# Softmax shifts carried in an unused row of the fp32 score products, and a new order of TensorE's groups within a quad of heads

## The chip, the cores and the metric

The kernel runs on one core of a Trainium2 chip. The metric is the time of one execution on the device in microseconds (us), the median of three runs. TensorE (PE in the profile) multiplies, VectorE (DVE), ScalarE (ACT) and GpSimd (POOL) work on elements, and SyncE (SP) issues transfers. Each engine works through its own list of instructions in order; they wait for each other on semaphores.

## What is computed

The program is a stack of eight layers over x [8, 256, 128] in float32. Three of them are attention with 16 heads of 8 dimensions, and these are what the change touches:

```python
# layer 1, attention: keys and values from the context, a mask, and group_prob times the probabilities
# layer 1, feed-forward: for each of 8 experts an attention of its own, times a gate per token
q = (x @ qw.T + qb_).reshape(B, S, H, Dh).transpose(0, 2, 1, 3)      # H = 16, Dh = 8, S = 256
k = (x @ kw.T + kb_).reshape(B, S, H, Dh).transpose(0, 2, 1, 3)
v = (x @ vw.T + vb_).reshape(B, S, H, Dh).transpose(0, 2, 1, 3)
scores = jnp.einsum('bhqd,bhkd->bhqk', q, k) * scale
p = jax.nn.softmax(scores, axis=-1)
o = jnp.einsum('bhqk,bhkd->bhqd', p, v)
o = o.transpose(0, 2, 1, 3).reshape(B, S, E) @ ow.T + ob_
acc = acc + o * g[..., None]
# layer 3, feed-forward: q and k rotated by position, a causal mask
```

## The kernel before

**Units and quads.** The three layers share one scheme. A unit is one batch element (in the experts, one batch element of one expert): there are 8 masked units, 64 expert units and 8 rotary units. A unit's 16 heads lie by rows: 128 rows are four strips of 32 rows, and each strip holds four heads of 8 rows. A quad k takes one head of each strip, so a unit has four quads (`ORDER = (0, 2, 1, 3)` gives the head of a strip that quad k takes). The four products of a quad use four strips of the PE array at once.

**What a quad does.** First a bf16 copy of the scores is made with queries on the partitions (`score_pair`, into the PSUM tensor PAIR of two banks, one for each head of a pair), and VectorE takes the negated maximum of each row from it (L614 in the experts, into `negM`). PE turns these maxima for two quads at a time (L493 for quads 2 and 3, L516 for quads 0 and 1) into MISC, and VectorE copies them to `shift` (L619). Then come the exact scores, with keys on the partitions, into the four banks of ST: 8 fp32 products (L468; the profile lists 16 records), and 8 bf16 products of `row_of` with `shift` that add the shift (L472); masks are added by products with the identity (L478). ScalarE takes the exponential from ST in two instructions of two banks each (L580). The values come from 8 fp32 products by halves t = 0, 1 (`value_half`, L446), which give the outputs and, through a column of ones, the denominators.

The bf16 queries and keys and the fp32 ones are written by POOL: `head_mask` keeps of the queries only the rows of one head, for each of the four heads of a strip in turn (L734 and L717, [128 x 1024] each), and the keys are copied (L735 and L718).

**Software pipeline.** `unit_pe` for unit u does the exact scores and values of unit u, the bf16 scores of unit u + 1, the projections of unit u + 2, and the end of unit u - 1. Small results share the one bank MISC in a fixed order: turned maxima (L493), turned outputs (L504), query and key projection (L540), turned maxima (L516), turned normalized outputs (L558), output projection (L521), value projection (L567). VectorE normalizes the outputs (reciprocal L633, scaling by the gate L638, product L643), adds them to x (L660) and takes the values out (L690); ScalarE takes queries and keys out with their bias (L588, L589) and the turned outputs (L597). In the rotary stage VectorE does the rotation instead (L674 to L677).

The order within a quad k is written out by hand: exact scores of quad k; first pair of the bf16 scores of quad k; the first half of the values of quad k - 1; the MISC group; the second half of the values; the second pair of the bf16 scores; and further MISC groups (L540 in quad 1, L558 in quad 2, L567 in quad 3). In the experts a head's products wait only until the head two before it has had its maximum taken, since that frees the bank:

```python
rows, n = strip(2 * half + i), 16 * v + 4 * k + 2 * half + i
if some(n - 1):
    pe.wait_ge(done["ex_max_taken"], n - 1)
```

With masks a pair waits until both banks are free. The exact scores of quad k wait for both exponentials of quad k - 1, as ST exists once. In the masked stage POOL (L710) and VectorE (L651) also multiply each exponential by group_prob, two heads each, and VectorE builds masks (L680, L683).

Of the kernel before, what the change touches and what calls it, by code (L numbers as in the profile page):

```python
# [17 lines left out]
ACT = mybir.ActivationFunctionType  # L18
# [3 lines left out]
NT = S // P  # L22
# [27 lines left out]
ORDER = (0, 2, 1, 3)  # L50

# [9 lines left out]
class Stream:  # L61

# [15 lines left out]
def program(nc, x_in, ctx_in, gp_in, mask_in, maskT_in, weights_in, consts_in, causal_in, sel_in, experts_in, out):  # L78
# [4 lines left out]
    with scope:  # L83
# [49 lines left out]
        qm = [qk[:, 4 * i:4 * i + 4, :] for i in range(2)]  # L133
        qm_bf = [qk_bf[:, 4 * i:4 * i + 4, :] for i in range(2)]
        kf_all = sb("kf", [P, 2, S])
        kf_bf_all = sb("kf_bf", [P, 2, S], BF16)
        kf = [kf_all[:, i, :] for i in range(2)]
# [257 lines left out]
        def unit_pe(pe, A, u):  # L395
            ep, own, nx, n2 = A.at(u)

            def score_pair(k, half):

                v = u + 1  # L400
# [53 lines left out]
            for k in range(4):  # L454
                if own:
# [25 lines left out]
                if nx:  # L481
                    score_pair(k, 0)
                valued = own if k > 0 else ep
                earlier = (k - 1, u) if k > 0 else (3, u - 1)
                if valued:
                    value_half(earlier[0], 0, earlier[1])
                if own and k == 0:
                    pe.wait_ge(done["ex_max_taken"], 16 * u + 16)
                    pe.wait_ge(done["ex_v_taken"], u + 2 if nx else u + 1)
                    if u >= 2:  # L490
                        pe.wait_ge(done["ex_added"], u - 1)
# [3 lines left out]
                if ep and k == 1:  # L495
                    pe.wait_ge(done["ex_o_copied"], 2 * u)
                    pe.wait_ge(done["ex_shift_ready"], 2 * u + 2 if own else 2 * u)
                    if A.turned and n2:
                        pe.wait_ge(done["rope_ready"], u + 3)
# [6 lines left out]
                if nx and k == 2:  # L506
                    pe.wait_ge(done["ex_max_taken"], 16 * (u + 1) + 8)
                    if n2:
                        pe.wait_ge(done["ex_qk_taken"], u + 3)
                    elif ep:  # L510
                        pe.wait_ge(done["ex_normed"], u)
# [6 lines left out]
                if ep and k == 3:  # L518
                    pe.wait_ge(done["ex_onT_ready"], u)
                    for t in range(NT):  # L520
                        mm = pe.matmul(MISC[:, t * P:(t + 1) * P], onT[:, t * P:(t + 1) * P], A.wo(u - 1), start=True, stop=True)  # L521
                    mm.then_inc(done["ex_projected"], 1)
                if valued:
                    value_half(earlier[0], 1, earlier[1])
                if nx:
                    score_pair(k, 1)
                if n2 and k == 1:
                    if A.gate is not None:
                        pe.wait_ge(done["expert_loaded"], ((u + 2) // B + 1) * 16)
                    if ep:  # L530
                        pe.wait_ge(done["ex_normed"], u)
                    elif own:
                        pe.wait_ge(done["ex_shift_ready"], 2 * u + 2)
                    if A.turned:
                        pe.wait_ge(done["rope_ready"], u + 3)
                    if some(u + 2):
                        pe.wait_ge(done["ex_v_taken"], u + 2)
                    pe.wait_ge(done["ln_yT"], A.batch(u + 2) // 2 + 1)
                    for a, (weight, data) in enumerate(A.qk(u + 2)[2:4] if A.turned else A.qk(u + 2)):
                        mm = pe.matmul(MISC[:, a * S:(a + 1) * S], weight, data, start=True, stop=True)  # L540
                    mm.then_inc(done["ex_qk_projected"], 1)
                if n2 and k == 0 and A.turned:
                    pe.wait_ge(done["ln_yT"], (u + 2) // 2 + 1)
                    if own:
                        pe.wait_ge(done["ex_shift_ready"], 2 * u + 2)
                    if u >= 2:
                        pe.wait_ge(done["ex_added"], u - 1)
                    if u >= -1:
                        pe.wait_ge(done["ex_v_taken"], u + 2)
                    for a, (weight, data) in enumerate(A.qk(u + 2)[0:2]):  # L550
                        mm = pe.matmul(MISC[:, a * S:(a + 1) * S], weight, data, start=True, stop=True)
                    mm.then_inc(done["ex_q_projected"], 1)
                if ep and k == 2:
                    pe.wait_ge(done["ex_normed"], u)
                    if nx:
                        pe.wait_ge(done["ex_shift_ready"], 2 * u + 3)
                    for t in range(NT):
                        mm = pe.transpose(MISC[:, t * P:(t + 1) * P], acc[:, t, :], ident)  # L558
# [1651 lines left out]
```

## Time and profile before

| | us |
|---|---|
| median of 3 runs | 2847.22 |
| lowest and highest | 2841.61 and 2853.22 |
| profiled execution | 2845.98 |
| its span, first to last instruction | 2844.2 |
| PE busy | 2468.9 (87%) |
| DVE busy | 1707.5 (60%) |
| ACT busy | 1145.0 (40%) |
| POOL busy | 794.1 (28%) |

The span is one profiled execution, so it stands 1.8 us below its own execution time. An engine's busy time is the union of its instructions. A matmul's end is modelled, so the distance between two starts says more than the duration given. Of the span, the masked units lie at about 745 to 966 us, the expert units at about 1026 to 2100, and the rotary units at about 2440 to 2595. The clock that a row of a stretch gives is the granted TensorE clock, as a share of 2.4 GHz.

### The profile page before, as it was taken

How to read it: one execution, taken by the hardware profiler on the slowest of the kernel's cores; microseconds unless marked ns; L12 is line 12 of the kernel's file. 1: busy time of each engine (PE TensorE's matmuls, PEld its weight loads, DVE VectorE, ACT ScalarE, POOL GpSimd, SP SyncE). 2: the span in 40 equal slices, each digit the busy share in tenths (PEclk: the TensorE clock that was granted, in tenths of full speed). 3: DMA queues.
4: the chain of work that ended last, by engine and by line, in shares of the span. 5: the costliest groups of instructions: out<-in, count | busy, mean ns of one | idle time of the engine just before them, and what ended most of it. 6: DMA issues, size and time to landing. Idle time of an engine off the chain costs nothing.

```text
span 2844.2 us, 63568 instructions
## 1 busy us (share of the span) xinstructions
PE 2468.9 (87%) x26662; PEld 1600.4 (56%) x26662; DVE 1707.5 (60%) x4127; ACT 1145.0 (40%) x1655; POOL 794.1 (28%) x772
## 2 busy tenths in 40 slices
PE   5766998986899679999999999999978775998999
PEld 4644676775455445555555555555545454565776
DVE  3695544443677567777777777777745555663111
ACT  3034223222233235555555555555534323234333
POOL 0235222223555333333333333333311001220000
PEclk8578899998899779999999999999989887898999
DMA  3035112222100000000000000000000001000000
GB/s 122 1 108 189 52 61 78 58 66 57 32 26 29 4 1 5 2 5 2 5 2 5 2 5 2 5 2 5 2 1 2 1 1 60 2 2 1 1 8 8
DMA packets 71545, 72.22 MB, mean 25 GB/s; under 512 B 51040, under 2 KB 64480, under 8 KB 68832
## 3 DMA queue, kind: packets, MB, share of 16 engines
q1 hardware_dynamic: 68944, 66.36, 7.3%
q8 instruction: 215, 3.52, 0.5%
q10 hardware_dynamic: 2320, 1.79, 0.2%
q14 instruction: 66, 0.54, 0.1%
HBM read 43.90 MB, written 24.25 MB: 24 GB/s over the span
## 4 chain that ended last, share of the span: by engine, by line
PE 73%; DVE 11%; issue 6%; POOL 4%; ACT 3%; DMA 1%; POOLq 0%; SPq 0%; DVEq 0%; PEldq 0%; ACTq 0%; another core or an unknown queue 0%
PE turned L468 12%; PE values L446 11%; PE pair L411 6%; PE pair L1445 4%; PE turned L1427 4%; PE misc L540 3%; PE turned L472 2%; PE values L790 2%; PE misc L567 2%; PE turned L773 2%; PE misc L521 2%; PE turned L478 2%; PE misc L504 2%; PE pair L427 1%; PE misc L838 1%
## 5 line engine op out<-in xcount | busy, mean ns | idle before, releaser
L614 DVE TENSOR_REDUCE negM<-pair 128x2 bf16<-128x512 f32 x1152 | 745.5, 692 | 316.2 <-PE pair L411 245.6
L580 ACT ACTIVATE PX<-turned 128x1024 f32<-128x1024 f32 (+1 forms) x640 | 606.7, 1000 | 541.0 <-PE turned L472 324.3
L468 PE MATMUL turned<-qk,kf 32*128 32x256 f32 (+1 forms) x5120 | 362.5, 397 | 8.3 <-ACT PX L580 3.2
L446 PE MATMUL values<-PX,values_of_heads 128*32 128x256 f32 (+1 forms) x4608 | 359.6, 385 | 0.3 <-ACT PX L580 0.3
L734 POOL TENSOR_TENSOR qk_bf<-mix,head_mask 128x1024 bf16<-128x1024 f32 x80 | 151.6, 1895 | 492.8 <-ACT mix L589 424.7
L468 PEld LDWEIGHTS turned<-qk,kf 32*128 32x128 f32 x5120 | 236.3, 185 | 84.2 <-issue 45.7
L411 PE MATMUL pair<-kf_bf,qk_bf 32*128 32x256 bf16 x2048 | 227.1, 272 | 7.8 <-DVE negM L614 6.2
L717 POOL TENSOR_TENSOR qk<-mix,head_mask 128x1024 f32<-128x1024 f32 x80 | 154.1, 1927 | 120.6 <-PE turned L472 107.5
L411 PEld LDWEIGHTS pair<-kf_bf,qk_bf 32*128 32x128 bf16 x2048 | 96.4, 93 | 127.6 <-DVE negM L614 65.5
L886 DVE TENSOR_REDUCE negM<-pair 128x2 bf16<-128x512 f32 x128 | 82.8, 692 | 117.9 <-PE pair L760 117.9
L2073 DVE SCALAR_TENSOR_TENSOR V64s<-pair,gates_all,V64s 128x128 f32<-128x128 f32 x128 | 36.0, 344 | 183.3 <-PE pair L1445 183.3
L446 PEld LDWEIGHTS values<-PX,values_of_heads 128*32 128x32 f32 x4608 | 91.4, 108 | 94.1 <-issue 65.4
L1620 ACT ACTIVATE PX<-turned,W 128x512 f32<-128x512 f32 x128 | 87.5, 687 | 139.1 <-PE turned L1427 135.8
L724 POOL TENSOR_TENSOR values_of_heads<-mix,C 128x128 f32<-128x128 f32 x160 | 61.7, 406 | 267.1 <-PE values L446 232.9
L472 PE MATMUL turned<-shift,row_of 32*128 32x256 bf16 (+1 forms) x2560 | 127.8, 266 | 0.0
L1445 PEld LDWEIGHTS pair<-late,PX 128*128 128x128 f32 x1024 | 118.5, 192 | 11.1 <-issue 10.5
L1640 POOL TENSOR_SCALAR rstd<-mv 128x16 f32<-128x16 f32 (+1 forms) x19 | 4.8, 251 | 416.8 <-DVE mv L1760 304.1
L1445 PE MATMUL pair<-late,PX 128*128 128x128 f32 x1024 | 119.8, 275 | 0.0
L1157 PE MATMUL turned<-C,mix 128*128 128x128 f32 x144 | 35.4, 419 | 94.2 <-DVE mix L1765 94.2
L1427 PE MATMUL turned<-on,late 128*128 128x512 f32 x256 | 116.8, 600 | 0.0
L859 ACT ACTIVATE PX<-turned 128x1024 f32<-128x1024 f32 x64 | 65.5, 1024 | 96.8 <-PE turned L777 96.8
L612 DVE TENSOR_REDUCE negM<-pair 128x1 bf16<-128x128 f32 (+1 forms) x256 | 73.8, 353 | 47.8 <-PE pair L427 47.8
(449 smaller groups left out, 4266.0 us busy)
## 6 DMA issues: line engine op xcount, KB each, us to landing
values_of_heads<-relay_on SPq DMA_DIRECT2D x16, 576.0 KB, 4.1
relay_mixed<-mix SPq DMA_DIRECT2D x8, 640.0 KB, 3.0
PX<-relay_mixed SPq DMA_DIRECT2D x8, 640.0 KB, 4.7
relay_on<-late SPq DMA_DIRECT2D x4, 1152.0 KB, 5.2
relay_on<-mix SPq DMA_DIRECT2D x4, 1152.0 KB, 5.2
relay_v<-V64s SPq DMA_DIRECT2D x4, 1040.0 KB, 6.1
relay_v<-late SPq DMA_DIRECT2D x4, 1040.0 KB, 5.9
V64s<-relay_v SPq DMA_DIRECT2D x4, 1040.0 KB, 7.5
```

The source lines that it names most:

```text
L411: mm = pe.matmul(PAIR[:, i, t * S:(t + 1) * S], qm_bf[v % 2][rows, ORDER[k], t * P:(t + 1) * P], kf_bf[v % 2][rows, :], start=True, stop=True)
L446: mm = pe.matmul(outs[r], V8[:, v % 2, t, 4 * r + ORDER[k], :], source[:, t * S:(t + 1) * S - q0], start=first, stop=last and not A.gp is ...
L468: pe.matmul(outs[t][r], kf[u % 2][strip(r), t * P:(t + 1) * P], qm[u % 2][strip(r), ORDER[k], first[t]:S], start=t == 0, stop=False)
L472: mm = pe.matmul(outs[t][r], row_of[strip(r), ORDER[k], :], shift[strip(r), k // 2, first[t]:S], start=False, stop=A.masks is None and t = ...
L540: mm = pe.matmul(MISC[:, a * S:(a + 1) * S], weight, data, start=True, stop=True)
L580: act.activation(PX[:, slot:slot + 2, 0:cols], ST[half][:, :, 0:cols], ACT.Exp, scale=8 ** -0.5).then_inc(done["ex_exped"], 1)
L614: ins = dve.tensor_reduce(M, PAIR[:, i, :].rearrange("p (t s) -> p t s", t=NT), X_AXIS, ALU.max, negate=True)
L717: pool.tensor_tensor(qm[v % 2], F[:, 0, :].unsqueeze(1).broadcast_to([P, 4, S]), head_mask[:, :].unsqueeze(2).broadcast_to([P, 4, S]), ALU ...
L734: pool.tensor_tensor(qm_bf[v % 2], F[:, 0, :].unsqueeze(1).broadcast_to([P, 4, S]), head_mask[:, :].unsqueeze(2).broadcast_to([P, 4, S]), ...
L1427: pe.matmul(bank[f], w("l3f_w1")[:, (i % E * 4 + f) * P:(i % E * 4 + f + 1) * P], yT_all[:, i // E * 512:(i // E + 1) * 512], start=True, ...
L1445: mm = pe.matmul(bank[4 + k % 2][:, t * P:(t + 1) * P], PX[:, k % 2 * 4 + f, t * P:(t + 1) * P], w("l3f_w2")[:, (k % E * 4 + f) * D:(k % E ...
L1620: act.activation(PX[:, i % 2 * 4 + f, :], bank[f], ACT.Gelu, bias=w("l3f_b1")[:, i % E * 4 + f:i % E * 4 + f + 1]).then_inc(done["l3f_gelu ...
```

## The change

The shift is no longer added by products of its own. In a strip, head a's products use only the 8 rows of head a, so the other rows are free. `SHIFT_ROW = (8, 16, 24, 0)` names for each head a row of another head. The roles of queries and keys are exchanged: now the keys are masked by head (`km`, four variants), with a one in the row SHIFT_ROW[a]; the queries (`qs`) are kept for all heads, in two variants, one for quads 0 and 1 and one for quads 2 and 3, whose shift rows are cleared by `keep`. The maxima are written to the columns SHIFT_ROW of `negM`, and VectorE adds the turned maxima into `qs`, where it copied them to `shift`.

```diff
-                            pe.matmul(outs[t][r], kf[u % 2][strip(r), t * P:(t + 1) * P], qm[u % 2][strip(r), ORDER[k], first[t]:S],
-                                      start=t == 0, stop=False)
-                    for t in range(NT):
-                        for r in range(4):
-                            mm = pe.matmul(outs[t][r], row_of[strip(r), ORDER[k], :], shift[strip(r), k // 2, first[t]:S],
-                                           start=False, stop=A.masks is None and t == NT - 1)
+                            mm = pe.matmul(outs[t][r], km[u % 2][strip(r), ORDER[k], t * P:(t + 1) * P], qs[u % 2][strip(r), k // 2, first[t]:S],
+                                           start=t == 0, stop=A.masks is None and t == NT - 1)
```
```diff
+            def take_shift(half, v):
+                dve.wait_ge(done["ex_max_turned"], 2 * v + half + 1)
+                dve.wait_ge(done["ex_masked"], v + 1)
+                Q = qs[v % 2][:, half, :]
+                dve.tensor_tensor(Q, Q, MISC[:, :].bitcast(BF16)[:, 0:S], ALU.add).then_inc(done["ex_shift_ready"], 1)
```
```diff
-                pool.tensor_tensor(qm[v % 2], F[:, 0, :].unsqueeze(1).broadcast_to([P, 4, S]), head_mask[:, :].unsqueeze(2).broadcast_to([P, 4, S]), ALU.mult)
-                pool.tensor_tensor(kf[v % 2], F[:, 1, :], one[:, 0:1].broadcast_to([P, S]), ALU.mult).then_inc(done["ex_masked"], 1)
+                for a in range(2):
+                    pool.tensor_scalar(qs[v % 2][:, a, :], F[:, 0, :], keep[:, a:a + 1], None, ALU.mult)
+                for a in range(4):
+                    ins = pool.tensor_scalar(km[v % 2][:, a, :], F[:, 1, :], head_mask[:, a:a + 1], setup_sum[:, SHIFT_ROW[a]:SHIFT_ROW[a] + 1], ALU.mult, ALU.add)
+                ins.then_inc(done["ex_masked"], 1)
```

The order of PE within quad k is written anew: the second pair of the quad before, the exact scores of quad k, the first pair of quad k, the products that use the whole array and come from MISC's list (in the rotary stage the first projection in quad 0; L540's in quad 1, L558's in quad 2, L521's in quad 3), then both halves of the values of quad k - 1, then the turns (L493's in quad 0, L504's in quad 1, L516's in quad 2, and L567's projection in quad 3):

```diff
             for k in range(4):
+                if k == 0 and own:
+                    score_pair(u, 3, 1)
+                elif k > 0 and nx:
+                    score_pair(u + 1, k - 1, 1)
...
+                if k > 0 and own:
+                    value_half(k - 1, 0, u)
+                    value_half(k - 1, 1, u)
```

So L540's group now stands ahead of L504's in MISC's order. L504's waits for the copies of queries and keys (`ex_qk_taken`); L540's no longer waits for the normalization. ScalarE's two exponentials of a quad are `exps(0)` and `exps(1)`; in quad 1 the copies of queries and keys and in quad 2 the copy of the turned outputs now stand between them:

```diff
+                    exps(0)
                 if n2 and k == 1 and not A.turned:
                     act.wait_ge(done["ex_qk_projected"], u + 3)
...
+                if ep and k == 2:
+                    act.wait_ge(done["ex_on_turned"], u)
+                    act.activation(onT[:, :], MISC[:, 0:S], ACT.Copy).then_inc(done["ex_onT_ready"], 1)
+                if own:
+                    exps(1)
```

VectorE's order follows: `max_head` takes one head where `max_pair` took two. A quad begins with the maxima of heads 2 and 3 of the quad before and goes on with heads 0 and 1 of its own; in quad 3 head 1's maximum comes after the addition to x.

```diff
+            for k in range(4):
+                if k == 0 and own:
+                    max_head(u, 3, 2)
+                    max_head(u, 3, 3)
+                elif k > 0 and nx:
+                    max_head(u + 1, k - 1, 2)
+                    max_head(u + 1, k - 1, 3)
+                if nx:
+                    max_head(u + 1, k, 0)
+                    if k < 3:
+                        max_head(u + 1, k, 1)
...
+                if nx and k == 3:
+                    max_head(u + 1, 3, 1)
```

## Rows read from the trace of the kernel before

**Rows 1.** Stretches: us, busy us of PE, PEld, DVE, ACT, POOL; clock, DMA.

```profile
330.00:740.00 410.00, 348.41 (x3384) 268.67 (x3386) 184.87 (x421) 107.68 (x152) 120.17 (x139) 0.91 0.23 67
740.00:980.00 240.00, 211.91 (x2619) 122.27 (x2615) 177.89 (x310) 76.03 (x101) 128.80 (x101) 0.97 0.07 21
1300.00:1600.00 300.00, 288.71 (x3862) 165.38 (x3866) 224.63 (x470) 171.57 (x234) 102.30 (x108) 1.00 0.01 3
```

**Rows 2.** Timeline (start, length, engine, line, operation): first score products, masked and experts.

```profile
826.52 1.15 PE L468 MATMUL turned<-qk,kf 32*128 32x256 f32 x16
...
856.51 1.15 PE L468 MATMUL turned<-qk,kf 32*128 32x256 f32 x16
...
1399.76 1.15 PE L468 MATMUL turned<-qk,kf 32*128 32x256 f32 x16
...
1416.40 1.15 PE L468 MATMUL turned<-qk,kf 32*128 32x256 f32 x16
```

**Rows 3.** The page's chain that ended last, by engine.

```profile
PE 73%; DVE 11%; issue 6%; POOL 4%; ACT 3%; DMA 1%; POOLq 0%; SPq 0%; DVEq 0%; PEldq 0%; ACTq 0%; another core or an unknown queue 0%
```

**Rows 4.** Timeline of one expert unit.

```profile
1400.72 0.40 PE L472 MATMUL turned<-shift,row_of 32*128 32x256 bf16 x8
...
1400.94 0.38 PE L411 MATMUL pair<-kf_bf,qk_bf 32*128 32x256 bf16 x4
1401.16 1.94 ACT L580 ACTIVATE PX<-turned 128x1024 f32<-128x1024 f32 x2 [2.31 <-PE turned L472]
...
1401.25 0.64 PE L446 MATMUL values<-PX,values_of_heads 128*32 128x256 f32 x8
1401.42 1.29 DVE L614 TENSOR_REDUCE negM<-pair 128x2 bf16<-128x512 f32 x2 [0.59 <-PE pair L411]
...
1401.83 0.29 PE L493 MATMUL misc<-ident_bf,negM 128*128 128x128 bf16 x2
...
1402.61 0.55 PE L411 MATMUL pair<-kf_bf,qk_bf 32*128 32x256 bf16 x4
...
1404.40 0.41 PE L411 MATMUL pair<-kf_bf,qk_bf 32*128 32x256 bf16 x4
...
1406.02 0.36 DVE L633 RECIPROCAL rden<-misc 128x16 f32<-128x16 f32 x2
1406.42 0.37 DVE L638 TENSOR_SCALAR rden<-rden,gates_all 128x16 f32<-128x16 f32 x2
...
1407.23 1.29 DVE L614 TENSOR_REDUCE negM<-pair 128x2 bf16<-128x512 f32 x2
...
1407.41 1.10 PE L540 MATMUL misc<-on,expert 128*128 128x256 f32 x4 [0.55 <-issue]
...
1408.55 0.47 ACT L588 ACTIVATE mix<-misc,expert 128x256 f32<-128x256 f32 x1 [1.97 <-PE misc L540]
...
1409.47 1.89 POOL L734 TENSOR_TENSOR qk_bf<-mix,head_mask 128x1024 bf16<-128x1024 f32 x1 [5.86 <-ACT mix L589]
...
1414.97 0.42 DVE L660 TENSOR_TENSOR x_all<-x_all,misc 128x256 f32<-128x256 f32 x1
```

**Rows 5.** Timeline of the masked stage, the gate scaling beside POOL.

```profile
945.55 2.51 POOL L710 TENSOR_TENSOR late<-PX,V64s 128x512 f32<-128x512 f32 x2 [1.51 <-ACT PX L580]
...
946.83 1.39 DVE L638 TENSOR_SCALAR rden<-rden,tanh_gain 128x16 f32<-128x16 f32 x2
```

**Rows 6.** Groups by line and shape, POOL, whole span: count, busy us, mean ns.

```profile
L718 POOL TENSOR_TENSOR kf<-mix,C 128x256 f32<-128x256 f32 x80 | 50.1, 626 | 0.0
...
L1640 POOL TENSOR_SCALAR rstd<-mv 128x16 f32<-128x16 f32 x11 | 2.9, 260 | 320.4 <-DVE mv L1760 304.1 <-DVE mv L1944 16.4
```

**Rows 7.** Timeline of the masked stage, VectorE beside POOL.

```profile
835.58 2.00 DVE L680 TENSOR_SCALAR V64s<-pv 128x512 bf16<-128x512 int32 x1
...
838.79 2.72 DVE L651 TENSOR_TENSOR mix<-PX,V64s 128x512 f32<-128x512 f32 x2
```

**Rows 8.** Timeline of the rotary stage, maxima of one pair.

```profile
2474.31 1.16 DVE L612 TENSOR_REDUCE negM<-pair 128x1 bf16<-128x128 f32 x4 [1.27 <-PE pair L427]
```

More of the change, by code:

```diff
@@ L481, in unit_pe @@
                 if nx:
[L482 to L486, printed above, removed]
+                    score_pair(u + 1, k, 0)
+                if n2 and k == 0 and A.turned:
+                    pe.wait_ge(done["ln_yT"], (u + 2) // 2 + 1)
+                    if u >= 2:
+                        pe.wait_ge(done["ex_added"], u - 1)
+                    if u >= -1:
+                        pe.wait_ge(done["ex_v_taken"], u + 2)
+                    for a, (weight, data) in enumerate(A.qk(u + 2)[0:2]):
+                        mm = pe.matmul(MISC[:, a * S:(a + 1) * S], weight, data, start=True, stop=True)
+                    mm.then_inc(done["ex_q_projected"], 1)
@@ new lines, in unit_pe @@
+                if n2 and k == 1:
+                    if A.gate is not None:
+                        pe.wait_ge(done["expert_loaded"], ((u + 2) // B + 1) * 16)
+                    if own:
+                        pe.wait_ge(done["ex_shift_ready"], 2 * u + 2)
+                    if A.turned:
+                        pe.wait_ge(done["rope_ready"], u + 3)
+                    if u >= 2:
+                        pe.wait_ge(done["ex_added"], u - 1)
+                    if some(u + 2):
+                        pe.wait_ge(done["ex_v_taken"], u + 2)
+                    pe.wait_ge(done["ln_yT"], A.batch(u + 2) // 2 + 1)
+                    for a, (weight, data) in enumerate(A.qk(u + 2)[2:4] if A.turned else A.qk(u + 2)):
+                        mm = pe.matmul(MISC[:, a * S:(a + 1) * S], weight, data, start=True, stop=True)
+                    mm.then_inc(done["ex_qk_projected"], 1)
@@ new lines, in unit_pe @@
+                if ep and k == 2:
+                    pe.wait_ge(done["ex_normed"], u)
+                    for t in range(NT):
+                        mm = pe.transpose(MISC[:, t * P:(t + 1) * P], acc[:, t, :], ident)
+                    mm.then_inc(done["ex_on_turned"], 1)
+                if ep and k == 3:
+                    pe.wait_ge(done["ex_onT_ready"], u)
+                    if nx:
+                        pe.wait_ge(done["ex_shift_ready"], 2 * u + 3)
+                    for t in range(NT):
+                        mm = pe.matmul(MISC[:, t * P:(t + 1) * P], onT[:, t * P:(t + 1) * P], A.wo(u - 1), start=True, stop=True)
+                    mm.then_inc(done["ex_projected"], 1)
@@ L527, in unit_pe @@
[L527 to L558, printed above, removed]
-                    mm.then_inc(done["ex_on_turned"], 1)
                 if n2 and k == 3:
@@ L617, in take_shift @@
-            def take_shift(half, n):
-                dve.wait_ge(done["ex_max_turned"], n)
-                dve.tensor_copy(shift[:, half, :], MISC[:, :].bitcast(BF16)[:, 0:S]).then_inc(done["ex_shift_ready"], 1)
-            for k in range(4):
-                if nx:
-                    max_pair(k, 0)
+                dve.wait_ge(done["ex_scored"], 16 * v + 4 * k + r + 1)
+                M = negM[:, k // 2, :, 32 * r + SHIFT_ROW[ORDER[k]]]
+                i = r % 2
+                if A.turned:
+                    for t in range(NT):
+                        ins = dve.tensor_reduce(M[:, t:t + 1], PAIR[:, i, t * S:t * S + (t + 1) * P], X_AXIS, ALU.max, negate=True)
+                else:
+                    ins = dve.tensor_reduce(M, PAIR[:, i, :].rearrange("p (t s) -> p t s", t=NT), X_AXIS, ALU.max, negate=True)
@@ L1741, in _ @@
             slink(dve.memset(shift[:, :, :], 0.0))
+            dve.wait_ge(setup["setup_dve"], n_setup[0])
+            slink(dve.tensor_scalar(keep[:, :], keep[:, :], -1.0, 1.0, ALU.mult, ALU.add))
             steps = [0]
```

110 lines of the change are left out of this document (50 added, 60 removed).

## The prediction

> **What bounds it now.** I read the stages first. The quad scheme runs in three stretches: 8 masked units, 64 expert units, 8 rotary units. TensorE is busy 212 of 240 us in the window of the masked stage and 289 of 300 us in one of the experts, at a granted clock of 0.97 and 1.00 [rows 1]. Then I measured the period of a unit, from one first score product to the same one a unit later: 826.52 to 856.51 in the masked stage (30.0 us), 1399.76 to 1416.40 in the experts (16.64) [rows 2]. The experts hold 64 × 16.64 = 1065 us, so the forecast is made there.
>
> The chain of waits says who sets that time: 73% of it is PE [rows 3]. Inside a unit PE has one large gap, 0.55 us ahead of the query/key projection (L540), which waits for the normalization, 1.39 us after its first reciprocal at 1406.02. The timeline of the unit gives the price of each step [rows 4]:
> - A quad's 16 score records (T below) hold PE 0.96 us before L472's shift products start (1399.76, 1400.72); those take 0.22.
> - A pair of heads of L411 takes 0.31 us up to the values (1400.94, 1401.25), 0.09 more than the 0.22 that products of this width need. I take 0.22 for the pair and 0.09 for each change of array form, here and elsewhere.
> - Half of the values (V) up to the transpose is 0.58 with one change, so both together 0.49 + 0.49 + 0.09 = 1.07.
> - ScalarE starts its two exps 1.40 us after T's start and needs 1.94 for both, 1.02 of it for the last. The next T waits for both, 0.14 after them.
> - VectorE: the first of a pair's two maxima starts 0.43 to 0.48 us after the pair; two take 1.29, so one lasts 0.69 and the next starts 0.61 later (rounded up). The second head's bank is free 0.43 + 0.61 + 0.69 + 0.05 = 1.78 us after the pair's start.
>
> That last figure decides. Before, pair 0-1 of a quad comes 1.79 us after pair 2-3 of the quad before (1402.61 to 1404.40). It just misses waiting.
>
> **The change, part by part: experts.** I lay the new order out on one clock, 0 at the pair (quad 3, heads 2-3) with which unit u now begins; all prices are of [rows 4] unless another group stands there.
>
> *L472 goes:* 4 × 0.22 = 0.88 us per unit off PE; exps start at T + 1.19, and ScalarE alone allows a T every 1.19 + 1.94 + 0.14 = 3.27. *Fewer changes of array form:* by the code 22 per unit before, 15 after, 7 × 0.09 = 0.6. *The normalization no longer stands ahead of L540:* 0.55. Less some small waits, PE would need about 14.2 us if nothing new held it.
>
> *The pairs stand around T.* Pair 2-3, T, pair 0-1 now follow each other: 0.22 + 0.96 = 1.18 us where VectorE needs 1.78. So each quad's head 1 waits 0.6 us, and all that is queued behind it on PE waits too: projections, values, transposes.
> - Quad 0: T 0.22. VectorE comes from the value copy (0.11, next op 0.35 later): maxima 2 and 3 at 0.46 and 1.07. Head 0 at 1.21, head 1 at 1.82, V 2.13, L493's transpose 3.18, next pair 3.40.
> - Quad 1: T 3.62. VectorE takes the shift at 3.57, now an add that I price as L660's (0.42; it was a copy). Maxima at 3.92 and 4.53, heads at 4.67 and 5.28, L540's products at 5.60, their result at 6.74. ScalarE has had its first exp since 5.83 and waits for it, as L588 and L589 now stand between the exps (each 0.47, 0.37 apart): second exp 7.48 to 8.50. PE: V 6.63, L504's transposes 7.72, next pair 8.31, T held by the exp until 8.64.
> - Quad 2: the normalization starts at 8.43 and takes 1.21 up to the next maximum (1406.02 to 1407.23), if POOL leaves it alone. It does not: POOL's L734, 1.89 us, follows the copies, here 7.66 to 9.55, and L638 is a small op with its operands in SBUF. With POOL idle its two took 0.37; in the masked stage, begun at 946.83 inside POOL's L710 (945.55 to 948.06), they took 1.39 and ended 0.16 after it [rows 5]. Here they end at 9.72 instead of 9.18. So maxima 2 and 3 of quad 1 come at 10.17 and 10.78, heads at 10.92 and 11.53, where PE was ready at 9.61: 1.9 us. Then L558's transpose 11.85, ScalarE's copy 12.33 and only then its second exp, 12.62 to 13.64; PE: V 12.22, L516's 13.27, pair 13.49, T 13.78 by the exp.
> - Quad 3: shift 13.61, maxima 13.96 and 14.57, heads 14.75 and 15.32, L521's 15.64, V 16.28, L567's 17.33, next unit 17.97.
>
> (The Trainium skill, SBUF — State Buffer, "Who interferes with whom", has GpSimd and VectorE lock a shared port pair for a whole instruction. The L638 rows agree; without such a lock the sum would be 17.4.)
>
> So 3.40 + 4.91 + 5.18 + 4.48 = **17.97 against 16.64, +1.33 per unit, +85 us**. Bounds: L638 running free gives 17.4, and with 0.02 less at each of the four waits 17.3 (+42); with POOL's following op (L735, as long as L718, 0.61 [rows 6]) holding the second L638 too, 18.6 (+125).
>
> *POOL.* Two tensor_scalars for the queries and four two-step ones for the keys, 256 columns each, replace L717 (as L734, 1.89) and L718 (0.61). No row has such an op: the nearest below is a 16-column tensor_scalar, 0.26, six of them 1.6 [rows 6]; the nearest above L710's 512 columns, 1.25 each, six of them 7.5 [rows 5]. I take 0.61 as in L718, in columns the nearest: 3.7, 1.2 more. They start after the unit before has its last T, about -2.6, and are first wanted by the shift at 13.6; even 7.5 are hidden. If that cover were gone the 1.2 would come in each unit, 96 us in all. No DMA moves; L540's loads of expert weights are asked for at the same place.
>
> (The Trainium skill, TensorEngine Tiling (Array Packing), "PSUM Bottleneck", says that after tiling the emptying of PSUM may bind. As a rule of throughput it would give VectorE's some 12.4 us a unit, under PE's 14.2, so the time of rival 1. Here the order binds, not the sum.)
>
> **Masked stage.** A masked T is longer (mask products), so the new wait of head 1 does not arise. But quad 1's normalization, its weighting (L651, 2.72 beside POOL) and the mask op L680 (2.00) [rows 7] now all lie ahead of maxima 2-3, for which quad 2's pair 0-1 waits; and pair (3, 2-3) waits for the residual add and one more maximum, 0.6. By the same laying out T to T is 6.0, then 7.6 to 8.9, 8.5 to 10.0, and 9.1: in sum 31.2 to 34.0 against 30.0. I take 32.0, +16 us for 8 units; ends 0 (the idle tenth of PE absorbs it) and +32.
>
> **Rotary stage.** A pair's four maxima take 1.16 [rows 8], less than a pair and the T with its masks need on PE: no wait. Saved: some 0.7 of L472 per unit; given back: two transposes that wait about 0.5 each for the rotation. +2, ends -6 and +8.
>
> **Rest.** Three small set-up ops and two clears of the shift buffer: +1.
>
> **Sum** against the profiled execution of 2846.0 (span 2844.2; the runs' median 2847.2 is 1.2 above): 2846 + 85 + 16 + 2 + 1 = **2950**.
>
> **Rivals.**
> 1. *The waits at head 1 do not come*, as VectorE, busy 225 of 300 us [rows 1], has room to slide. PE alone gives 14.2: 64 × (14.2 - 16.64) = -156, 2690; with half of the 3.8 us of waits 16.1, -35, 2811. For it: 2.0 us of PE work do go. Against: the kernel's own pair at 1402.61 lasts 0.55 instead of the 0.38 of 1400.94 [rows 4], the same wait in small. It decides if a bank is free within 1.2 us of its pair. Chance 0.15.
> 2. *No change:* only quad 2's knot is loose, 17.97 - 1.33 = 16.6, about 2846 + a few. For it: the masked stage's L638 has both short and long cases. Chance 0.07.
> 3. *The clock falls.* PE's waits grow to 3.8 us of a unit. In the heads stage PE was busy 348 of 410 us and the mean clock was 0.91 [rows 1]. With 0.91 in the experts PE's 14.2 grow by 10%, 1.4 × 64 = +90, 3040. Against: the masked stage is busy 88% at 0.97. (The Trainium skill, TensorE: Matmul & The Clock Gate, has the throttled clock as the default and activity releasing it; by that 3040 is possible.) Chance 0.06.
> 4. *POOL's six ops take over 2.5 us each*, then with 3.3 for the rest POOL sets the unit: at 2.6, 18.9, 3010. Chance 0.02.
>
> My forecast has 0.70; its own range is 2885 to 3010 (the ends above: 42 + 0 - 6 and 125 + 32 + 8). To leave out no more than 0.2 I reach down to 2830, over most of the no-change case, and up to 3015. Faster by over 0.5% (14 us, about what a measurement of this kernel can tell): 0.15; within: 0.07; slower: 0.78.
>
> **What would show it.** In the timeline of an expert unit: T to T near 3.4, 5.0, 5.1 and 4.4; L411's pair 0-1 lasting some 0.9 to 1.0 us in every quad, PE held by negM; the two L638 over 0.8 us; ScalarE idle between its exps in quads 1 and 2; L472 gone; granted clock 1.00; POOL's six ops under 4 us. It is wrong if the unit comes out under 17.0: then the pairs did not wait, or L638 ran free and the other prices were too high.

## The result, and the profile after

The changed kernel is slower by 8%: its median is 3077.7 us (four runs, 3073.97 to 3085.51) against 2850.2 (2841.61 to 2859.24), a ratio of 1.080 with a 95% interval of 1.076 to 1.084. The forecast had the direction, but 2950 and even its upper end of 3015 were too low. The profiled execution took 3074.5 us, 228.6 more than the one of before; these two are compared here.

Where the 228.6 lie. A stage is taken from the start of its first record of exact score products to the start of its last one (before, after):

```
us                                  before   after   difference   forecast
masked stage, first to last start    219.9   229.8      +9.9        +16
from it to the experts                81.0    73.1      -7.9          0
experts, first to last start        1057.1  1288.4    +231.3        +85
from them to the rotary stage        341.5   337.4      -4.1          0
rotary stage                         145.2   144.0      -1.2         +2
the rest (ahead and behind)                             +0.6         +1
```

So the experts hold all of it. Two stretches of the changed kernel (us, busy us of PE, PEld, DVE, ACT, POOL, then the granted clock, DMA): the first is in the experts, to set beside the third of [rows 1], the second is the masked stage, to set beside the second of [rows 1].

```profile
1300.00:1600.00 300.00, 266.01 (x2652) 150.95 (x2655) 200.87 (x382) 141.97 (x192) 104.56 (x144) 0.83 0.01 3
740.00:980.00 240.00, 198.34 (x2364) 117.56 (x2364) 161.37 (x271) 74.28 (x99) 135.76 (x124) 0.98 0.07 20
```

The clock in the experts was 1.00 and is 0.83, while TensorE is still shown busy 266 of 300 us. In the masked stage it is 0.98, where it was 0.97. The page's own row of the clock (40 slices, in tenths) and the chain of waits, against [rows 3]:

```profile
PEclk8578999997998788888888888888887989698999
...
PE 61%; DVE 25%; issue 5%; POOL 4%; ACT 2%; DMA 1%; POOLq 0%; SPq 0%; DVEq 0%; PEldq 0%; another core or an unknown queue 0%; ACTq 0%
```

VectorE's share of the chain went from 11 to 25%. The timeline of one expert unit after (start, length, engine, line, operation, idle time before it and what ended it), against [rows 4]. The unit starts at 1500.17 with the pair (quad 3, heads 2-3) and the next one at 1520.65:

```profile
1500.17 0.28 PE L414 MATMUL pair<-kf_bf,qk_bf 32*128 32x256 bf16 x2
...
1501.45 0.90 PE L414 MATMUL pair<-kf_bf,qk_bf 32*128 32x256 bf16 x4
...
1503.50 0.28 PE L414 MATMUL pair<-kf_bf,qk_bf 32*128 32x256 bf16 x2
...
1505.29 0.39 PE L414 MATMUL pair<-kf_bf,qk_bf 32*128 32x256 bf16 x2 [0.21 <-DVE negM L621]
...
1507.50 1.02 ACT L581 ACTIVATE PX<-turned 128x1024 f32<-128x1024 f32 x1
1507.69 1.89 POOL L754 TENSOR_TENSOR qk_bf<-mix,head_mask 128x1024 bf16<-128x1024 f32 x1 [3.40 <-ACT mix L593]
...
1508.43 0.40 PE L414 MATMUL pair<-kf_bf,qk_bf 32*128 32x256 bf16 x4
...
1508.67 1.15 PE L475 MATMUL turned<-qs,qk 32*128 32x256 f32 x16
1508.94 1.24 DVE L669 TENSOR_SCALAR rden<-rden,gates_all 128x16 f32<-128x16 f32 x2
1509.54 0.61 POOL L755 TENSOR_TENSOR kf_bf<-mix,C 128x256 bf16<-128x256 f32 x1
...
1511.37 0.39 PE L414 MATMUL pair<-kf_bf,qk_bf 32*128 32x256 bf16 x2 [1.55 <-DVE negM L621]
...
1513.98 0.61 PE L414 MATMUL pair<-kf_bf,qk_bf 32*128 32x256 bf16 x4
...
1514.20 2.09 PE L475 MATMUL turned<-qs,qk 32*128 32x256 f32 x16
...
1516.49 1.82 POOL L735 TENSOR_SCALAR qs<-mix,keep 128x256 f32<-128x256 f32 x2 [6.34 <-PE turned L475]
...
1518.29 2.16 POOL L737 TENSOR_SCALAR qk<-mix,head_mask,setup_sum 128x256 f32<-128x256 f32 x4
...
1520.65 0.28 PE L414 MATMUL pair<-kf_bf,qk_bf 32*128 32x256 bf16 x2
```

From one pair 2-3 to the next (1500.17, 1503.50, 1508.43, 1513.98, 1520.65) the quads last 3.33, 4.93, 5.55 and 6.67 us; the forecast had 3.40, 4.91, 5.18 and 4.48. The first two quads are as laid out and the third is 0.37 longer. In the last one no wait explains the length: its 16 score records take 2.09 us where the same records took 1.15 at 1508.67. The same unit cut at its quads, in the columns of the stretches above:

```profile
1500.00:1503.40 3.40, 3.24 (x44) 1.67 (x43) 2.93 (x5) 1.92 (x2) 0.00 (x0) 1.00 0.00 0
1503.50:1508.40 4.90, 4.56 (x50) 2.58 (x48) 2.82 (x5) 2.95 (x5) 1.47 (x3) 1.00 0.00 0
1508.40:1514.00 5.60, 3.84 (x47) 1.88 (x48) 4.55 (x10) 2.39 (x5) 1.75 (x2) 0.96 0.02 3
1514.00:1520.60 6.60, 6.60 (x49) 4.22 (x48) 3.44 (x6) 2.27 (x4) 3.96 (x6) 0.51 0.01 2
```

TensorE waits 1.55 us in quad 2, and then runs all of quad 3 at half its rate, 1.2 instead of 2.4 GHz. This repeats in nearly every unit: 20.48 us from one to the next, apart from three units at the start of the stage and the last.

### The profile page after: what moved, and what is told of

It reads as the page before. It is cut to its first block, busy times and chain, and to the rows that moved or that the text cites. A ratio compares the mean times of both kernels' runs of the same rounds, so it can differ in the third digit from the quotient of the medians.

```text
span 3072.7 us, 59002 instructions
## 1 busy us (share of the span) xinstructions
PE 2564.4 (83%) x24102; PEld 1653.7 (54%) x24102; DVE 1779.4 (58%) x4132; ACT 1150.3 (37%) x1655; POOL 915.2 (30%) x1092
## 4 chain that ended last, share of the span: by engine, by line
PE 61%; DVE 25%; issue 5%; POOL 4%; ACT 2%; DMA 1%; POOLq 0%; SPq 0%; DVEq 0%; PEldq 0%; another core or an unknown queue 0%; ACTq 0%
PE values L449 11%; DVE negM L621 8%; PE turned L475 5%; PE pair L414 4%; PE pair L1465 4%; PE turned L1447 4%; PE misc L509 3%; DVE rden L669 3%; PE misc L521 2%; PE misc L572 2%; PE values L810 2%; PE misc L551 2%; PE turned L793 2%; PE pair L430 1%; PE misc L858 1%
## 5 line engine op out<-in xcount | busy, mean ns | idle before, releaser
L581 ACT ACTIVATE PX<-turned 128x1024 f32<-128x1024 f32 (+1 forms) x640 | 622.0, 1000 | 755.6 <-PE turned L475 508.6
L475 PE MATMUL turned<-qs,qk 32*128 32x256 f32 (+1 forms) x5120 | 430.6, 438 | 4.9 <-ACT PX L581 4.7
L414 PE MATMUL pair<-kf_bf,qk_bf 32*128 32x256 bf16 x2048 | 307.5, 306 | 138.6 <-DVE negM L621 127.0
L475 PEld LDWEIGHTS turned<-qs,qk 32*128 32x128 f32 x5120 | 288.2, 211 | 33.6 <-issue 12.8
L735 POOL TENSOR_SCALAR qs<-mix,keep 128x256 f32<-128x256 f32 x160 | 148.5, 937 | 415.2 <-PE turned L475 389.6
L449 PEld LDWEIGHTS values<-PX,values_of_heads 128*32 128x32 f32 x4608 | 131.1, 119 | 134.0 <-issue 90.4
L737 POOL TENSOR_SCALAR qk<-mix,head_mask,setup_sum 128x256 f32<-128x256 f32 x320 | 172.5, 551 | 0.0
L664 DVE RECIPROCAL rden<-misc 128x16 f32<-128x16 f32 x160 | 29.6, 226 | 166.6 <-PE misc L551 166.6
L628 DVE TENSOR_TENSOR qs<-qs,misc 128x256 f32<-128x256 f32 x160 | 67.2, 420 | 97.7 <-PE misc L563 58.1
```

Of the source, the lines that this page charges most:

```text
L414: mm = pe.matmul(PAIR[:, i, t * S:(t + 1) * S], qm_bf[v % 2][rows, ORDER[k], t * P:(t + 1) * P], kf_bf[v % 2][rows, :], start=True, stop=True)
L449: mm = pe.matmul(outs[r], V8[:, v % 2, t, 4 * r + ORDER[k], :], source[:, t * S:(t + 1) * S - q0], start=first, stop=last and not A.gp is ...
L475: mm = pe.matmul(outs[t][r], km[u % 2][strip(r), ORDER[k], t * P:(t + 1) * P], qs[u % 2][strip(r), k // 2, first[t]:S], start=t == 0, stop ...
L581: act.activation(PX[:, slot:slot + 2, 0:cols], ST[half][:, :, 0:cols], ACT.Exp, scale=8 ** -0.5).then_inc(done["ex_exped"], 1)
L735: pool.tensor_scalar(qs[v % 2][:, a, :], F[:, 0, :], keep[:, a:a + 1], None, ALU.mult)
L737: ins = pool.tensor_scalar(km[v % 2][:, a, :], F[:, 1, :], head_mask[:, a:a + 1], setup_sum[:, SHIFT_ROW[a]:SHIFT_ROW[a] + 1], ALU.mult, A ...
```

## The experiments

Two costs were to be told apart. **The order:** pair 2-3, score products and pair 0-1 next to each other, and the maxima queued behind the normalization, make TensorE wait (the forecast's 17.97 us a unit). **The clock:** those waits also make the clock fall, which costs some 2.4 us more. The rival to both was that the new products or POOL's new ops cost the time. All edits are in the expert stage alone, except those of a3 and a4, and what c1 and c2 take over from a3. The ratios are to the kernel before, measured beside each run, with their 95% intervals. The code is shortened.

**a1: the waits filled with work.** The score products of quad 2 are issued twice:

```diff
+for _ in range(2 if A.gate is not None and k == 2 else 1):
     for t in range(NT):
         for r in range(4):
             mm = pe.matmul(outs[t][r], km[...], qs[...], start=t == 0, stop=...)
```

> The changed kernel, but in the experts the 16 score records of quad 2 are issued twice, the second time over the first; the copy runs on TensorE while it would otherwise wait for VectorE's maxima (1.55 us idle in each unit at 1509.8 to 1511.4), so the unit has more work for TensorE and no shorter chain. Theory (the waits let the clock fall, and the half clock in quad 3 costs 2.3 us a unit): the granted clock goes back to 1.00 in the experts, the unit from 20.48 to 18.1 to 18.4 us, the time from 3075 to 2920 to 2945. Rival (VectorE's chain sets the unit, the clock falls beside it and costs nothing): the unit stays at 20.3 to 20.6 whatever the clock does, the time at 3065 to 3085.

Measured: 2944.0 us, ratio 1.036 (1.032 to 1.041). TensorE does 0.96 us more in each unit, and the kernel is 134 us faster than the changed one by the medians, 125 by the ratios. Its stretch in the experts, and the doubled products with the pair behind them:

```profile
1300.00:1600.00 300.00, 274.69 (x3298) 158.87 (x3296) 224.89 (x431) 159.21 (x215) 119.63 (x167) 1.00 0.01 3
...
1507.79 2.01 PE L476 MATMUL turned<-qs,qk 32*128 32x256 f32 x32
1510.48 0.39 PE L414 MATMUL pair<-kf_bf,qk_bf 32*128 32x256 bf16 x2 [0.69 <-DVE negM L622]
```

The clock is 1.00 and the unit 18.10. As the pair still waits 0.69 for the maxima, the doubled products lie wholly in what was a wait, and 18.10 is the length of the new order at full clock. That splits the 3.84 us a unit of the change: 18.10 - 16.64 = 1.46 by the order, 20.48 - 18.10 = 2.38 by the clock.

**a2: VectorE's gate scaling without POOL beside it.** POOL's bf16 writes wait until the normalization is done:

```diff
+if ep and A.gate is not None:
+    pool.wait_ge(done["ex_normed"], u)
 pool.tensor_tensor(qm_bf[v % 2], F[:, 0, :]..., head_mask..., ALU.mult)
```

> The changed kernel, but in the experts POOL writes the bf16 queries and keys of unit u + 2 only after the normalization of unit u, so VectorE's gate scaling (L669, 0.66 us each beside POOL, 0.23 alone) does not meet it. Theory: the scaling falls from 1.24 to 0.37 us for two, TensorE's wait in quad 2 from 1.55 to about 0.7; if that is enough for the clock, the unit is 17.4 to 17.7 and the time 2870 to 2895, otherwise the unit stays near 20 and the time above 3000. Rival (POOL has nothing to do with the scaling's length, the new operands do): L669 stays at 0.6 us each and the time within 0.5%.

Measured: 2892.8 us, ratio 1.017 (1.014 to 1.021), clock 1.00, unit 17.22. The time is as the theory had it, the unit a little under its 17.4 to 17.7.

```profile
1502.40 0.37 DVE L669 TENSOR_SCALAR rden<-rden,gates_all 128x16 f32<-128x16 f32 x2
...
1503.46 1.89 POOL L756 TENSOR_TENSOR qk_bf<-mix,head_mask 128x1024 bf16<-128x1024 f32 x1 [5.70 <-DVE acc L674]
...
1503.96 0.39 PE L414 MATMUL pair<-kf_bf,qk_bf 32*128 32x256 bf16 x2 [0.67 <-DVE negM L621]
```

The two scalings take 0.37 instead of 1.24, the pair's wait falls from 1.55 to 0.67, and the unit, against a1's at the same clock, from 18.10 to 17.22: 0.87 or 0.88 us at each step. The clock came back with it: the hold of 0.87 us on VectorE cost TensorE's rate as well, 0.88 + 2.38 = 3.26 us a unit in all.

**a3 and a4: the two halves of the change.** a3 has the new products (shift row, POOL's ops, the add on VectorE) in the old order of unit_pe and unit_dve; a4 is the changed kernel with the old products, with their 8 shift products a quad, so it has the new order. The two orders of PE for one quad, in short (the lines with a minus are the changed kernel and a4, those with a plus the kernel before and a3):

```diff
-score_pair(u + 1, k - 1, 1); scores(k); score_pair(u + 1, k, 0); products into MISC; value_half(k - 1, 0); value_half(k - 1, 1); turns into MISC
+scores(k); score_pair(k, 0); value_half(k - 1, 0); MISC group; value_half(k - 1, 1); score_pair(k, 1); further MISC groups
```

> The shift in an unused row alone (masked keys, kept queries, no shift products, the shift added by VectorE), with all engines in the order of the kernel before. Theory (all of the loss is in the order): L472's 0.22 us is saved in three of four quads, in quad 0 VectorE's maxima take it back: unit 15.9 to 16.2 instead of 16.64, clock 1.00, time 2800 to 2825, ratio 0.98 to 0.99. Rival (the new operands cost: POOL's ops of 0.92 us, VectorE's add of 0.42 instead of a copy of 0.28): ratio 1.00 or more.

> The new order alone, with the score and shift products of the kernel before. Theory (all of the loss is in the order, by pairs that stand too close and the normalization late): the shift products lengthen the distance from pair 2-3 to pair 0-1 from 1.18 to 1.40 us, so head 1 waits 0.4 instead of 0.6, and the unit is 18.0 to 18.4 at full clock; whether the clock falls here too is open: if it does the unit is 19.5 to 20.5. Time 2930 to 3085, ratio 1.03 to 1.08. Rival (the order is harmless, the new operands cost): ratio 1.01 or less.

Measured: a3 2802.7 us, ratio 0.984 (0.980 to 0.989), unit 16.00; a4 2987.8 us, ratio 1.052 (1.048 to 1.056), 35 of its units 18.07 and 25 near 19.1. Their stretches of the experts (first a3, then a4), a4's masked stage, and a4's wait in quad 2:

```profile
1300.00:1600.00 300.00, 287.26 (x3414) 157.61 (x3410) 239.99 (x490) 178.99 (x245) 133.19 (x186) 1.00 0.01 3
```

```profile
1300.00:1600.00 300.00, 270.88 (x3466) 165.12 (x3468) 221.32 (x422) 154.42 (x211) 90.95 (x96) 0.96 0.01 3
750.00:960.00 210.00, 184.78 (x2169) 108.76 (x2168) 137.01 (x226) 61.66 (x82) 110.47 (x88) 0.92 0.08 23
...
1502.66 0.39 PE L414 MATMUL pair<-kf_bf,qk_bf 32*128 32x256 bf16 x2 [1.33 <-DVE negM L625]
```

The new products alone, in the old order, gain 1.6%; the new order alone costs 5.2%. The rival is out: by themselves neither the new products nor POOL's ops make the kernel slower. a4's clock fell too, in some units only, and also in its masked stage, where a unit took 34.1 us.

The two parts do not add up. Together they would give 0.984 × 1.052 = 1.036, and the changed kernel is at 1.080. At full clock the new products gain nothing in the new order, 18.07 against 18.10 us a unit: the wait in quad 2 is 1.33 with the old products and 1.55 with the new ones, longer by the 0.22 us that the shift products took. The longer wait goes with the half rate in every unit instead of in some, and the experts last 1288.4 instead of 1173.6 us. In the masked stage the new products do gain in the new order, 229.8 instead of 247.4 us.

**b1: only a wait, in the kernel before.** Six more VectorE reductions of two 256-column rows each stand behind the normalization, so nothing but the maxima comes later:

```diff
 ins.then_inc(done["ex_normed"], 1)
+if A.gate is not None:
+    for i in range(6):
+        dve.tensor_reduce(hold[:, 2 * i:2 * i + 2], C[:, 0:512]..., X_AXIS, ALU.max, negate=True)
```

> The kernel before, but VectorE takes six more maxima of a constant (0.61 us apart, 3.7 us in a unit) behind each normalization in the experts; nothing reads them. They hold the maxima of quad 1's second pair back, so TensorE waits about 2.4 us in quad 2 as it does in the changed kernel, in the order of before. Theory (such a wait alone lets the clock fall): granted clock in the experts about 0.8 to 0.85, unit 20.5 us or more, time 3090 or more. Rival (the clock falls for another reason, as the form or the order of the products in the changed kernel): clock 1.00 and unit 18.8 to 19.4, time 2985 to 3025.

Measured: 3102.2 us, ratio 1.086 (1.083 to 1.090), most units 20.52 and a few 21.7 to 22.1. The theory's time and unit were met. Its wait (2.4 us) and its clock (0.80 to 0.85) were not: the wait was 1.73, and the clock 0.91, as the half rate lasts shorter in most units:

```profile
1300.00:1600.00 300.00, 262.75 (x3114) 141.85 (x3106) 233.65 (x468) 140.79 (x190) 81.65 (x87) 0.91 0.01 3
...
1499.28 2.09 PE L469 MATMUL turned<-qk,kf 32*128 32x256 f32 x16
...
1517.48 1.20 PE L412 MATMUL pair<-kf_bf,qk_bf 32*128 32x256 bf16 x4 [1.73 <-DVE negM L615]
```

A wait of 1.73 us in a unit of the old order and the old products is enough for records at half rate in every unit (1.75 to 2.09 for the score products of quad 3 in the units at 1440 to 1920 us, 1.15 in the other quads). The clock is lost by the wait, not by what the change multiplies.

**a5: the maxima ahead of the normalization.** The changed kernel, with one move on VectorE:

```diff
 if k > 0 and nx: max_head(u + 1, k - 1, 2); max_head(u + 1, k - 1, 3)
+if late_norm: normalize(k, 2)      # experts: behind quad 1's maxima 2-3, not ahead of them
```

> The changed kernel, but in the experts VectorE takes the maxima of heads 2 and 3 of quad 1 ahead of the normalization instead of behind it (POOL as in the changed kernel). Theory (the knot in quad 2 is the maxima queued behind the normalization): pair 0-1 of quad 2 no longer waits 1.55 us, but about 0.6 for its second head, and L514 then waits for the normalization, 0.9 us; the idle is in two pieces, the clock 1.00, the unit 17.2 to 17.8 and the time 2870 to 2910. Rival (only POOL's meeting the gate scaling matters): the scaling is still late, the unit within 0.3 of 20.48 and the clock 0.83.

Measured: 2892.9 us, ratio 1.014 (1.012 to 1.015), clock 1.00, unit 17.21. The theory was met. A wait of 0.81 for the normalized outputs has taken the place of the 1.55:

```profile
1514.70 0.44 PE L514 MATMUL misc<-C,acc 128*128 128x128 f32 x2 [0.81 <-DVE acc L648]
```

**a6: the pair away from the score products.** To the edit of a2 comes a move on PE alone: pair 2-3 of each quad stands directly behind the values, ahead of the turns into MISC, and no longer ahead of the next score products.

```diff
+if A.gate is None:
     if k == 0 and own: score_pair(u, 3, 1)
     elif k > 0 and nx: score_pair(u + 1, k - 1, 1)
...
 value_half(k - 1, 0, u); value_half(k - 1, 1, u)
+if A.gate is not None and nx:
+    score_pair(u + 1, k, 1)
```

> The changed kernel with POOL's wait as in the run before (unit 17.22), and in the experts the second pair of a quad stands behind the values of that quad, ahead of the turn, instead of right ahead of the next score products. The distance from pair 2-3 to pair 0-1 grows from 1.2 us by the turn: to 1.6, 1.9, 1.6 and 1.9. Theory (a bank is free 1.78 us after its pair's start, and TensorE pays what is missing): the second heads of pairs 0-1 wait 0.2 or nothing instead of 0.6, the unit is 16.0 to 16.6, the time 2800 to 2840. Rival (VectorE's sum of work or ScalarE sets the unit): it stays at 17.0 to 17.3.

Measured: 2993.8 us, ratio 1.049 (1.046 to 1.051); the unit is 18.53, some are 19.7 to 20.6, the clock 0.98. Theory and rival both missed: it is slower than a2 by 1.3 us a unit.

```profile
1526.28 0.39 PE L414 MATMUL pair<-kf_bf,qk_bf 32*128 32x256 bf16 x4
...
1526.93 0.42 DVE L631 TENSOR_TENSOR qs<-qs,misc 128x256 f32<-128x256 f32 x1 [1.15 <-PE misc L566]
1527.27 1.89 DVE L624 TENSOR_REDUCE negM<-pair 128x2 bf16<-128x512 f32 x3
...
1528.62 0.39 PE L414 MATMUL pair<-kf_bf,qk_bf 32*128 32x256 bf16 x2 [0.21 <-DVE negM L624]
```

This is quad 3 of a unit at full clock, and it holds most of the loss (4.90 us against a2's 4.07). The pair was there at 1526.28, but VectorE had been idle for 1.15 us when it went on at 1526.93, and took the shift add (L631) first: its list has the add ahead of those maxima, and the add waits for the MISC group L566, which now comes behind the pair on PE. This is read from the trace; no run shows it apart. My theory looked at PE's order and took the bank's 1.78 us as fixed; that figure holds only while VectorE's list lets the maxima go first. So a6 does not test the 1.78 us rule, and a run in which both lists are moved together, in this order, was not made.

**a8: the same extra work in another quad.** As a1, but quad 0's score products are doubled, where there is no long wait:

```diff
-for _ in range(2 if A.gate is not None and k == 2 else 1):
+for _ in range(2 if A.gate is not None and k == 0 else 1):
```

> The changed kernel with the first score products of quad 0, instead of quad 2, issued twice in the expert stage: the same extra work as in a1 (0.96 us at full clock, same result), but in a quad where PE waited only some 0.6 us. Laid out from the trace of the changed kernel: the second products cover the wait of head 1 in quad 0 (0.6), so quad 0 grows from 3.33 to some 3.8, and the 1.6 us of waits ahead of and inside the pair of quad 2 stay as they are. Theory (the clock is lost by the stretch of waits between quad 1 and quad 2, wherever else PE works): the clock still falls once in each unit, experts at 0.83 to 0.88, unit 20.5 to 21.2, 3080 to 3140 us. Rival (it is the sum of PE's work in the unit that counts, which is the same as in a1): clock 1.00, unit 18.4 to 18.7, 2960 to 2990 us.

Measured: 3088.3 us, ratio 1.084 (1.081 to 1.086), clock 0.83, unit 20.48 (at the theory's lower edge).

```profile
1300.00:1600.00 300.00, 268.78 (x2882) 159.74 (x2885) 202.81 (x383) 141.29 (x192) 103.68 (x144) 0.83 0.01 3
...
1512.64 0.39 PE L414 MATMUL pair<-kf_bf,qk_bf 32*128 32x256 bf16 x2 [1.56 <-DVE negM L622]
...
1514.39 1.94 PE L449 MATMUL values<-PX,values_of_heads 128*32 128x256 f32 x16
```

The sum of TensorE's work in a unit is that of a1, and the time is some 135 us longer by the ratios. So the place of the work counts: the wait of 1.56 us is untouched, and the records behind it run at half rate (16 value records in 1.94 us; 1.07 in the earlier quads).

**c1 and c2: a version that beats both kernels.** c1 takes a3 and removes its largest gap (0.54 us ahead of the query and key projection) in the experts: that projection at the end of quad 0, the turn of the outputs and pair 2-3 around the first half of the values in quad 1, and a2's wait on POOL. c2 adds the move of a5.

```diff
-if n2 and k == 1:                 # query and key projection
+if n2 and k == (0 if early else 1):
@@ quad 1
-value_half(0, 0); turn of the outputs; value_half(0, 1); score_pair(1, 1)
+turn of the outputs; value_half(0, 0); score_pair(1, 1); value_half(0, 1)
@@ c2, VectorE
+normalize(k, True)                # behind max_pair(1, 1)
```

> The shift in an unused row with the order of the kernel before (unit 16.00), and in the experts the query and key projection moved from quad 1 to the end of quad 0 (their copies by ScalarE too), the turn of the outputs in quad 1 ahead of the first half of the values, the second pair ahead of the second half, and POOL's bf16 writes behind the normalization. Theory: the wait of 0.54 us ahead of the projection goes, the projection fills the 0.3 us that quad 0 lacks between its pairs: unit 15.2 to 15.5, clock 1.00, time 2755 to 2775, ratio 0.967 to 0.975. Rival (VectorE binds as soon as TensorE's wait goes): unit 15.9 to 16.1, ratio 0.984.

> c1 with VectorE taking the maxima of quad 1's heads 2-3 ahead of the normalization, in the expert stage. c1's unit was 15.85, and in its pair of quad 2 the heads waited 0.17 to 0.27 us each for maxima that had stood behind the normalization. Theory (these waits end, and nothing else is late): unit 15.3 to 15.5, 2765 to 2780 us. Rival (the normalization now pushes the maxima of quad 2's heads 0-1 and the shift behind it, so the wait only moves): unit 15.8 to 15.9, 2790 to 2800 us.

Measured: c1 2795.7 us, ratio 0.980 (0.978 to 0.982), unit 15.86. The theory missed, and its rival, that VectorE's list takes over, came close (15.9 to 16.1 us a unit): pair 0-1 of quad 2 now waits for maxima that stand behind the normalization.

```profile
1400.88 0.49 DVE L656 TENSOR_TENSOR acc<-misc,rden 128x128 f32<-128x128 f32 x2
...
1401.29 2.57 DVE L625 TENSOR_REDUCE negM<-pair 128x2 bf16<-128x512 f32 x4
...
1402.63 0.39 PE L413 MATMUL pair<-kf_bf,qk_bf 32*128 32x256 bf16 x2 [0.17 <-DVE negM L625]
```

c2: 2781.8 us, ratio 0.975 (0.973 to 0.978), unit 15.60, between theory (15.3 to 15.5) and rival (15.8 to 15.9): about half of the gain expected. In quad 2 the pair (2, 2-3) now waits a little for the maxima that the normalization pushed back (0.66 for its four records, 0.38 where none wait). TensorE is shown with next to no idle time in the experts:

```profile
1300.00:1600.00 300.00, 298.51 (x3502) 160.55 (x3499) 243.21 (x501) 183.46 (x252) 138.90 (x192) 1.00 0.01 3
...
1410.52 0.66 PE L413 MATMUL pair<-kf_bf,qk_bf 32*128 32x256 bf16 x4
```

## Why the prediction was right, and where it was wrong

**The failed step** is the clock. The forecast kept 1.00 in the experts while it added 3.8 us of waits to a unit. It put the falling clock aside as its third rival, argued against it from the masked stage (busy 88% at 0.97), gave it 0.06, and priced it at 3040. In its place stands 2.38 us a unit (a1 against the changed kernel), or 2.38 × 64 = 152 us by the unit; from first to last start of the stage it is 140.3 (1148.1 in a1, 1288.4 in the changed kernel), as the first units and the last have less of it. The rival's price was low as well: it spread a mean clock of 0.91, taken from another stage, over TensorE's 14.2 us of work; the clock was 0.83. Two arguments were weak. The share of busy time does not tell it: the changed experts are shown busy 89% at 0.83, the changed masked stage 83% at 0.98. And the laying out itself had the warning, 1.9 us of waiting in quad 2 (1.31 of it ahead of head 0, the wait that measured 1.55), where the unit of before has one large gap, of 0.55; I added the waits up instead of looking at the longest. (The Trainium skill, TensorE: Matmul & The Clock Gate, "A second HAM failure mode: psum-queue depth-cycling", tells of a kernel that goes through PSUM banks and whose clock swings between the two levels by short idle spells between groups. The trace of this case agrees in that TensorE waits for a PSUM bank and the granted clock goes between 1.00 and 0.51 in each unit; here one wait of 1.55 us a unit was enough.)

**Right, by a1 at full clock:**
- The order: 18.10 against 17.97, the quads 3.33, 4.93, 5.44, 4.39 (starts at 1499.29, 1502.62, 1507.55, 1512.99 and 1517.38 in a1) against 3.40, 4.91, 5.18, 4.48. So +85 was +93 by the unit, and +90.9 from first to last start.
- Head 1 waits in every quad: the four records of a pair last 0.90 and 0.91 in quads 0 and 3 and 0.99 in quads 1 and 2, where they last 0.39 without a wait.
- ScalarE is without an exp between its two in quads 1 and 2, by the copies and by the turned outputs (in the changed kernel 1505.8 to 1507.5 and 1510.9 to 1513.0).

**Mis-sized terms:**
- The scaling held by POOL: 0.54 us longer in the forecast (ending at 9.72 instead of 9.18), 0.87 measured (1.24 against 0.37), since POOL's following op (L755, 0.61) held the second one too. The forecast had that as its upper bound, 18.6; at full clock the unit was 18.10. With the scaling free it had 17.4; a2 measured 17.22. (The Trainium skill, SBUF — State Buffer, "Who interferes with whom", has the two engines lock their shared ports for whole instructions; a2 agrees, 0.37 against 1.24.)
- Masked stage: +0.75 a unit (30.75 against 30.0) where +2.0 was taken, and 31.2 was the lower end of the laying out. Its score products start 5.87, 8.46, 7.69 and 8.73 apart; quad 2 had been given 8.5 to 10.0. In the unit looked at, the mask op and the weighting took 0.42 and 1.28 (from 902.44 on), not the 2.00 and 2.72 of [rows 7], as POOL was idle from 901.83 to 905.02.
- POOL's six ops: 1.82 + 2.16 = 3.98 us against 3.7, "under 4" by a hair. But the sizes behind it were both off: 0.92 for the one-step and 0.55 for the two-step ones, not 0.61 each. They were hidden, as expected.
- Rotary: 19.65 against 19.56 a unit, +0.1 as a unit, -1.2 over the stage; +2 was forecast.

**The other rivals:** that the waits at head 1 don't come, that only quad 2's knot is loose, and that POOL sets the unit, all fell by the timeline of the changed kernel. The first had one thing right: what was saved is real in the old order, where a3 gains 0.64 us a unit from the new products.

**Open:** what decides exactly. In the experts a wait of 1.55 to 1.73 us lost the clock in each unit (the changed kernel, b1, a8), one of 1.33 (a4) and one of 0.83 (a6) in some units, and waits of 0.67 to 0.81 kept it (a1, a2, a5). But the changed masked stage has waits of 1.29, 1.53 and 1.92 in its unit and keeps the full clock until a wait of 2.53, which ends at 946.75, so the length of one wait does not settle it:

```profile
740.00:947.00 207.00, 173.67 (x2082) 102.47 (x2082) 146.78 (x240) 64.76 (x86) 124.29 (x116) 1.00 0.07 23
947.00:950.40 3.40, 3.40 (x26) 1.91 (x23) 1.30 (x2) 0.00 (x0) 0.00 (x0) 0.50 0.00 0
```

Open too is why three kernels with different work came to 20.48, 20.48 and 20.52 us a unit.

## What to carry to other kernels

When a change to an order adds waits on TensorE, lay the unit out, look at the longest single wait and not at the sum or the busy share, and price a second case in which the work behind it runs at half rate; the first test is to fill that wait with useless products, since a kernel that gets faster by doing more has shown the clock. Move a group on one engine's list only together with its partner on the other's: a6 lost 1.3 us a unit, by its trace to a VectorE list that still had another op first. Test the parts of a bundled change alone: here the arithmetic was a gain of 1.6%, the order a loss of 5%, both together a loss of 8%, more than the parts; and the arithmetic in the old order, with a few groups moved in the experts, came to a gain of 2.5%.

## What was not expected of the hardware

- Three kernels, with the new order, with 0.96 us more work in it, and with the old order and a wait, settle at 20.48, 20.48 and (but for a few units) 20.52 us a unit, at clocks of 0.83, 0.83 and 0.91. In a8 the extra work made the unit no longer. So the length of a unit that loses the clock once in each round can say little of its work; why it stays in step is not shown.
- The half rate outlasts the wait by far: 1.55 us of waiting is followed, some 2.2 us later, by 6.6 us at 0.51, in which TensorE is shown busy throughout.
- Two [128 x 16] scalings on VectorE, 0.37 us alone, take 1.24 beside POOL: the first ends when POOL's large op does (from 1507.69, 1.89 long), the second when POOL's next does (from 1509.54, 0.61 long).
